# Gathers paced by the matrix engine's transposes, and matrix products that nobody reads, in a routed feed-forward kernel

**Trace summary.** One profiled execution on the slowest core, in us unless ns is written; L12 is line 12 of the kernel. 1 busy time (PEld: TensorE's weight loads), 2 busy tenths in 40 slices (PEclk: granted clock), 3 DMA queues, 4 the chain that ended last, 5 costly groups with the idle time before them and its releaser, 6 DMA issues.

```text
span 455.0 us, 8174 instructions
## 1 busy us (share of the span) xinstructions
PE 324.5 (71%) x2332; PEld 200.8 (44%) x2332; DVE 310.7 (68%) x667; ACT 297.0 (65%) x862; POOL 140.0 (31%) x222
## 2 busy tenths in 40 slices
PE   6434799918577535788878598868889863359993
PEld 6424799914133211222323223233343652359993
DVE  4740344339779979999799999989897457024431
ACT  2711455622899998999899889996676471135552
POOL 5277214420044470025010250105310107710453
PEclk9998799976679755875878778698996755669998
DMA  8574255431377999003000030002100754424540
GB/s 263 190 246 131 81 138 161 130 111 66 114 197 202 217 227 180 1 1 94 0 1 2 0 94 0 2 0 68 29 0 1 226 186 139 131 85 125 168 153 23
DMA packets 37992, 47.60 MB, mean 105 GB/s; under 512 B 4288, under 2 KB 26816, under 8 KB 37696
## 3 DMA queue, kind: packets, MB, share of 16 engines
q1 hardware_dynamic: 33616, 36.20, 29.9%
q0 software_dynamic: 2560, 6.30, 4.3%
q10 hardware_dynamic: 1776, 4.60, 2.9%
HBM read 24.02 MB, written 6.29 MB: 67 GB/s over the span
## 4 chain that ended last, share of the span: by engine, by line
PE 35%; DVE 20%; ACT 17%; issue 13%; DMA 6%; SPq 3%; another core or an unknown queue 3%; POOL 1%; DVEq 0%; POOLq 0%; ACTq 0%
PE PS L1380 10%; PE PS L1390 8%; ACT R L847 7%; DVE R L1188 6%; ACT R L855 4%; PE PS L1519 3%; DVE R L1173 3%; ACT CL L847 3%; DVE CL L1173 2%; PE PS L1322 2%; DMA R<-rows_d,R 2%; SPq L449 2%; PE PS L1501 2%; PE PS L1313 2%
## 5 line engine op out<-in xcount | busy, mean ns | idle before, releaser
L1188 DVE TENSOR_TENSOR R<-PS,MB 128x1024 int32<-128x1024 int32 (+1 forms) x96 | 98.1, 1036 | 12.3 <-PE PS L1501 12.0
L742 ACT ACTIVATE R<-PS,R 128x128 f32<-128x128 f32 x184 | 52.4, 368 | 77.0 <-PE PS L1380 32.8
L855 ACT ACTIVATE R<-R 128x1024 f32<-128x1024 f32 x64 | 80.1, 1261 | 10.6 <-DVE R L1188 10.6
L847 ACT ACTIVATE R<-R 128x384 f32<-128x384 f32 (+2 forms) x192 | 77.1, 408 | 6.9 <-DVE R L1173 6.9
L1380 PE MATMUL PS<-R 128*128 (+1 forms) x368 | 56.8, 302 | 23.4 <-issue 12.6
L1486 PE MATMUL PS<-R 64*128 64x512 bf16 (+3 forms) x256 | 40.9, 373 | 31.2 <-DVE CL L1173 15.4
L1519 PE MATMUL PS<-R,V 128*32 128x256 f32 (+3 forms) x512 | 59.5, 554 | 5.1 <-ACT R L855 5.0
L1380 PEld LDWEIGHTS PS<-R 128*128 128x128 f32 x368 | 49.7, 210 | 26.4 <-issue 24.4
L1173 DVE SCALAR_TENSOR_TENSOR R<-PS,MA 128x1024 f32<-128x1024 f32 x64 | 59.7, 949 | 0.9 <-PE PS L1486 0.7
L1390 PE MATMUL PS<-R 128*128 (+1 forms) x368 | 50.7, 282 | 0.7 <-ACT R L742 0.7
L1501 PE MATMUL PS<-QPS,R 64*128 64x512 bf16 (+3 forms) x256 | 38.8, 353 | 13.8 <-DVE R L1173 8.9
(11 more groups left out here) (162 smaller groups left out, 454.9 us busy)
## 6 DMA issues: line engine op xcount, KB each, us to landing
R<-w SPq DMA_DIRECT2D x38, 258.0 KB
R<-R SPq DMA_DIRECT2D x32, 128.0 KB, 2.4
R<-R SPq DMA_DIRECT2D x16, 256.0 KB, 8.0
QPS<-R SPq DMA_DIRECT2D x32, 128.0 KB, 2.6
R<-w ACTq DMA_DIRECT2D x8, 258.0 KB
rows_d<-X SPq DMA_DIRECT2D x8, 256.0 KB, 3.8
R<-w ACTq DMA_DIRECT2D x1, 2048.0 KB, 8.5
rows_d<-R SPq DMA_DIRECT2D x8, 256.0 KB, 2.5
```

The source lines that it names most:

```text
L742: last = act.activation(HT[:, k % 2, c * P:(c + 1) * P], PS[:, k % 2, c * P:(c + 1) * P], ACT.Gelu, bias=W1[:, k, F + c:F + c + 1])
L847: act.activation(e, e, ACT.Exp, scale=SCALE, accum_out=aggf[:, ds(s + (2 * i + par) * STEPS, 1)])\
L855: act.activation(w, w, ACT.Ln, bias=1.0, scale=1.0).then_inc(s_ln, 1)
L1188: dve.tensor_tensor(weights(v)[:, :, at:at + n].bitcast(i32), PS[:, SLOTS[slot(b_fill(v, g))], 0:n].bitcast(i32), spread(mask, 1, 2), ALU. ...
```

**Old kernel.**

| | before |
|---|---|
| median of 3 runs | 454.05 us |
| the profiled execution, its time | 456.81 us |
| the profiled execution, its span | 455.0 us |
| PE busy in the span | 324.5 us (71%) |
| DVE / ACT / POOL busy | 310.7 / 297.0 / 140.0 us |
| granted TensorE clock, mean | 0.805 of full |
| first stage: idle of PE ahead of its first transpose | 6.80 us |
| second stage: idle of PE ahead of its first transpose | 4.15 us |
| one bf16 matmul of up to 512 columns (L1486, mean) | 0.373 us |
| shares of the chain that ended last: PE, DVE, ACT | 35%, 20%, 17% |
| the same: "issue" | 13% |
| the same: "another core or an unknown queue" | 3% |

**Reference program.**

```python
def ffn(x, Wg, W1, b1, W2, b2):
    prob = softmax(einsum('snd,ed->sne', x, Wg))
    top1_idx, top1_prob = argmax(prob), max(prob)
    y = zeros_like(x)
    for e in range(8):
        h = gelu(einsum('snd,fd->snf', x, W1[e]) + b1[e])
        ye = einsum('snf,df->snd', h, W2[e]) + b2[e]
        y = y + where(top1_idx == e, ye * top1_prob, 0.0)
    return y

x = x + 0.5 * ffn(layernorm(x), ...)
x = x + attention(layernorm(x), ...)
x = x + 0.5 * ffn(layernorm(x), ...)
```

**Modification.** From the fifth tile on, GpSimd issues the gather of tile t only when TensorE has transposed tile t - 4. And TensorE multiplies a 128 x 128 tile of bf16 ones with 512 columns of ones into bank 6 of PSUM, 12 times ahead of `slot_tokens` and 14 times behind it; nothing reads the sums.

```diff
+AHEAD = 4
...
                 for t in range(NT):
+                    if t >= AHEAD:
+                        pool.wait_ge(s_px, r * NT + t - AHEAD + 1)
                     pool.indirect_dma_start(XS[:, t, :], None, rows_d,
                                             bass.IndirectOffsetOnAxis(source[:, t:t + 1], 0))\
                         .then_inc(s_xl[t], 16)
...
+            def idle_products(n):
+                for _ in range(n):
+                    pe.matmul(PS[:, 6, :], onesb[:, :],
+                              spread(onesb[:, :].rearrange("p (o n) -> p o n", o=1), 1, TB),
+                              start=True, stop=True)
...
             def ffn(r):
+                idle_products(12)
                 slot_tokens(r)
+                idle_products(14)
                 pe.wait_ge(s_pos, r + 1)
                 sorted_transpose(r, 0)
```

**Estimate beforehand.** The prediction saw two stops in the chain of waits, 23.9 us, as the time to gain: 16 us from them plus 4 us from a warmer TensorE, 20 us less in all, giving 434 us, between 424 and 449.

**Outcome.** The kernel now needs 3.8% less time.

The kernel took 436.75 us (median of four runs, 435.48 to 438.11) against 454.14 us before (four runs beside them, 451.23 to 457.11). The ratio is 0.962, with a 95% interval of 0.955 to 0.969: faster by 17.4 us. The forecast was 434, between 424 and 449.

The account below looks back on a forecast made before the run.

Parts of the forecast that it names:

- The stops are what goes: Both expert stages: the chain of waits stands 11.75 and 12.10 us, ending with the burst of sixteen gathers; thinning it saves time.
- Engines wait for instructions whose fetch stands behind the gathers: Both expert stages, during the gather burst: engines stand 11.75 and 12.10 us because their next instructions' fetch queues behind the gathers.
- About seven gathers out instead of eleven when the engines get there, and the paced rows still in time: Expert stages' first slots: fewer gathers issued at the stop; a gather lands in 6.14 us, four slots take 7.8.
- Two thirds of the 23.9 us gone, 16 us: Both expert stages: of 23.9 us of stops, 16 us goes; the first fetch still meets four gathers and the weight loads.
- Scatters start later but have slack: GpSimd in the expert stages: scatters start some four slots later, with slack until the last slot, so no cost counted.
- A warm TensorE and the products, another 4 us: Each stage: two or three eight-matmul groups run nearer 1.15 than 2.04 us, TensorE not cooling and extra products warming it: 4 us.

**Why the prediction was right in its time and wrong in its reading.**

The main cause of the gain: before, GpSimd issued sixteen gathers with 1.25 us from start to start, and in such a run of indirect DMAs what TensorE finishes becomes known to VectorE and ScalarE late, up to 12 us late. Pacing the gathers breaks the run. With the pacing alone the kernel took 435.72 us, as fast as with the whole change (436.75); with the products that nobody reads alone 454.19, ratio 0.998 (0.993 to 1.002) to the kernel before. That the spacing of the gathers is the cause is shown; by what way a run of them holds TensorE's signals is not.

**The stops are what goes.** The prediction took the two stops of the chain, 11.75 and 12.10 us, for the time to be gained, since they ended with the burst of gathers. That held in the main. The first is gone, and 1.94 us is left of the second.

**Engines wait for instructions whose fetch stands behind the gathers.** The prediction read the stops in this way, and this step failed. Probes were added to the kernel before, behind the first slot's GELU: three activations on ScalarE that wait for no other engine, and a copy on VectorE that waits for the last of them. The activations ran at 35.67 and the copy at 36.42, while the work that waited for TensorE stood to 48.4. Between 34 and 48 us no instruction queue moved anything. What was late is what TensorE signals. The Trainium skill's page "Runtime: NRT & Kernel Launch" (Instruction fetch mechanics) says that an engine fetches its code over a DMA queue of its own in blocks of 16 KiB. This case's trace agrees for one queue, 0.33 MB in 20 packets; a second queue that the profile calls one of instructions moved 20 packets of half that size. In the second stage of the kernel before one packet of the first queue came at 390.5 to 390.75 us, 11 us before ScalarE went on; with the products alone, where that stop was 13.96 us, none came between 387.5 and 402 us. Nor was it the amount of the gathers' data: with rows of half the bytes the kernel took 455.89 us (one run), and the second stage's stop ended 1.32 us after the last gather's issue. The Trainium skill's page "DMA: Bandwidth & Descriptors" (Queues, rings and completion order) has each DMA engine take turns between queues packet by packet. The trace agrees in that 144 packets of weights passed among the gathers in the stop.

**About seven gathers out instead of eleven when the engines get there, and the paced rows still in time.** Both held. Eleven gathers were out when TensorE had done what it could, at 39.02 us before, and seven at the same place after the change, at 36.34. The rows were in time: in the steady part of the first stage TensorE stood in no wait for a gather, and a slot followed the other every 1.9 to 2.0 us. (Four slots at 1.9 us are 7.6 and not 7.8 us, which changes nothing beside the 6.14 of a gather.) That gathers must be held back to TensorE's pace is not needed, though. With 0.65 us of GpSimd's own work ahead of each gather from the fifth on, which puts them 1.76 us apart and lets all run ahead, the kernel took 431.88 us, ratio 0.950 (0.942 to 0.958).

**Two thirds of the 23.9 us gone, 16 us.** The term was too small: all of the first stop and 10.2 us of the second went (12.10 less 1.94), 22 us. Part of that was lost again elsewhere, as the next point tells.

**Scatters start later but have slack.** This step failed in part. For the end of the stage it held: the last scatter of the first stage left 0.27 us after its slot was done. But the delayed scatters form runs of their own, which the prediction put at nothing. In the first stage five were issued 1.26 to 1.35 us apart from 57.49, and in and behind this run TensorE stood idle 1.94 and 2.08 us. In the second three followed the last gather 1.3 us apart, and TensorE stood idle 0.75 and 2.48 us. Some 7 us were lost at these two places (4.0 + 3.2), where before no wait of TensorE was longer than 0.34 us.

**A warm TensorE and the products, another 4 us.** The part that comes from the stop's end arrived: the third slot's group of eight matmuls, the first behind the stop, took 2.07 us before and 1.15 after, in both stages, and the granted clock from 47 to 54 us was 0.64 of full before and 1.00 after. The pacing alone gives this too. The products' part did not show in the kernel's time: the first group of eight took 1.13 us after the change, 2.04 before and 2.05 with the pacing alone, yet without the products the kernel was no slower. In the first stage they brought the third slot 1.5 us nearer to the first gather's issue (11.1 against 12.5 us). In the second it was 10.5 us with and without them: with the faster first slots the sixth gather followed at once (without the products GpSimd paused 0.77 us ahead of it), and TensorE waited 1.94 us there, 0.35 without the products. With the products alone, the stops were 12.91 and 13.96 us, and the second ended 1.31 us after the last gather's issue, much as before. A faster start gains nothing where the gathers set the end of the stop behind it.

The two stages add up so: from the first gather's issue to the third slot's matmuls it took 23.6 and 22.6 us before, 11.1 and 10.5 after, 24.7 us less together. From there to the end of the stage it took 2.5 and 2.9 us more. That leaves the 19.3 us by which the two stages are shorter.

So 434 against 436.75 is in part luck, errors of opposite sign: the stops taken as 16 us instead of 22, the products' share of the 4 us of clock that the kernel's time does not show, and some 7 us of new waits at the scatters that were put at nothing.

**What to carry to other kernels.**

When several engines stop at once with no transfer named, look at what they have in common: here VectorE and ScalarE both waited for TensorE's signals. A probe that waits for another signal, or for none, tells a sleeping engine from a withheld signal in one run. Where other engines hang on TensorE's signals, try setting GpSimd's indirect DMAs apart: 0.65 us of other work between two of them was enough here (431.88 us), and cheaper than tying them to TensorE (435.72 us). After spreading one run, look for the next place where the delayed ones bunch.

**What the runs showed of the hardware that was not expected.**

- In a run of indirect DMAs 1.25 to 1.35 us apart, what TensorE had finished by the trace became visible to VectorE and ScalarE up to 12 us late in the kernel before, and up to 13.8 with the products alone. In the second stages of the four kernels with gathers back to back (the one before, the products alone, half the bytes, the probes) ScalarE went on 1.23 to 1.32 us after the run's last issue ended. Not everything stands to that end: VectorE's sum of the coefficients came through in the middle of these runs, at 393.65 in the kernel before. At 1.76 us apart no stop was seen. The limit between them was not tried.
- It holds for gathers of 1,024 B and of 512 B rows, and for scatters. It does not hold for a signal from ScalarE to VectorE (0.03 us at the beginning of the stop). The last packets of the run's last gather ended within 0.2 us of ScalarE's start in the second stage (402.2 to 402.3 against 402.13, and 400.9 to 401.0 against 401.01 with half the bytes), so issuing and landing were not separated.
- It does not begin with the run. Before, TensorE's first transposes and its first eight matmuls were answered promptly up to 35 us, ten microseconds into the run, and the coefficient sum was the first to wait. Why then is open. Open too is whether TensorE's signal or the end of its matmuls is late, since the trace models those ends.
- In the first stage of the kernel before ScalarE went on only at 48.32, when GpSimd had also done the memset and copies behind the gathers (48.06). In all four kernels this was 2.78 to 2.84 us after the last gather's issue, and 0.26 to 0.33 us after the copies. VectorE went on at 46.82 before, at 45.43 with half the bytes, and at 48.42 with the products alone and with the probes. The same memset held nothing in the kernel after, where it began at 54.80 and the GELU of 55.40 came 0.04 us after its matmuls. What releases which signal was not separated.
- An indirect DMA of 128 rows costs GpSimd mostly 0.94 to 0.95 us of issue for either row size.
